# The first image's tile order, the row copies and the place of the centres in a class-centre smoothing kernel

## The edit

In the first image (and the first three steps of the second) odd blocks are transposed into `yt_ps`, which the second half does not need yet, and blocks 2 and 3 of a group are loaded into free parts of `blend`; in these steps TensorE transposes block i before it adds block i-1 to the sums. GpSimd copies the row numbers of the next block instead of those of the current one, in one copy instead of two (two are left in the step that writes the table). VectorE makes the centres at the end of the first step of an image; they stood before the maxima of that step.

```diff
         s_setup_pe = sem("s_setup_pe")
-        s_load = [sem(f"s_load{n}") for n in range(2)]
+        s_load = [sem(f"s_load{n}") for n in range(U)]
...
+        def alone(b, j, u):
+
+            return live(b, j, u, 0) and not live(b, j, u, CONV)
...
+        def stage_of(b, u):
+
+            if first_image(b) and u >= 2:
+                return blend[:, u].rearrange("p t c -> p (t c)").rearrange("p (k n) -> p k n", k=KC)
+            return stage[:, u % 2]
+
+        def xt_of(b, j, u):
+
+            if alone(b, j, u) and u % 2:
+                return yt_ps[:, :, :].rearrange("p k n -> p (k n)").rearrange("p (t c) -> p t c", t=T)
+            return xt_ps[:, :, :]
...
+        def rows_place(b, j, u):
+
+            return ring_group(b, j, 1) * U + u + 1 if u + 1 < U else ring_group(b, j, 2) * U
 
         @block.sync
...
-                    if behind(b, j, u, 2):
-                        sp.wait_ge(s_xt, done(i - 2))
-                    sp.dma_start(stage[:, u % 2], x_v[b, :, :, bass.ds((j * U + u) * PIX, PIX)]).then_inc(s_load[u % 2], 16)
+                    lag = U if first_image(b) else 2
+                    if behind(b, j, u, lag):
+                        sp.wait_ge(s_xt, done(i - lag))
...
+                    sp.dma_start(stage_of(b, u), x_v[b, :, :, bass.ds((j * U + u) * PIX, PIX)]).then_inc(s_load[u], 16)
...
-                if behind(b, j, u, GATHER + U):
-                    pool.wait_ge(s_gather[u], landed(T * (b * GROUPS + j - GROUPS) - 1))
-                    pool.wait_ge(s_yt, done(n - U, KC))
...
-                pool.wait_ge(s_index, done(n))
-                kept = index[:, bass.ds(ring_group(b, j, 1) * U + u, 1)].rearrange("p a t -> p (a t)")
-                nc.gpsimd.tensor_copy(rows[:, u, 0:T // 2], kept[:, 0:T // 2]).then_inc(s_rows[0], 1)
-                if fresh:
-                    pool.wait_ge(s_centre, b)
-                    pool.dma_start(table, centre[:, :]).then_inc(s_table, 16)
-                    pool.wait_ge(s_table, landed(b - 1))
-                nc.gpsimd.tensor_copy(rows[:, u, T // 2:T], kept[:, T // 2:T]).then_inc(s_rows[1], 1)
-                pool.wait_ge(s_const, 5)
-                pool.wait_ge(s_rows[0], done(n))
-                pool.wait_ge(s_rows[1], done(n))
...
+                if gathers:
+                    if behind(b, j, u, GATHER + 1):
+                        pool.wait_ge(s_rows, done(n, 2))
+
+                    if behind(b, j, u, GATHER + U):
+                        pool.wait_ge(s_yt, done(n - U, KC))
...
+                        pool.wait_ge(s_centre, b)
...
+                    if behind(b, j, u, ROWS + U):
+                        pool.wait_ge(s_gather[ahead], landed(T * ((b * GROUPS + j) - GROUPS + (u + 1) // U) - 1))
+                    else:
+                        pool.wait_ge(s_index, done(i - ROWS))
+                    kept = index[:, bass.ds(rows_place(b, j, u), 1)].rearrange("p a t -> p (a t)")
+                    if fresh:
+                        nc.gpsimd.tensor_copy(rows[:, ahead, 0:T // 2], kept[:, 0:T // 2]).then_inc(s_rows, 1)
+                        pool.wait_ge(s_const, 5)
+                        pool.dma_start(table, centre[:, :]).then_inc(s_table, 16)
+                        pool.wait_ge(s_table, landed(b - 1))
+                        nc.gpsimd.tensor_copy(rows[:, ahead, T // 2:T], kept[:, T // 2:T]).then_inc(s_rows, 1)
+                    else:
+                        nc.gpsimd.tensor_copy(rows[:, ahead, :], kept).then_inc(s_rows, 2)
...
-                if isinstance(j, int) and j == 0 and u == 0 and live(b, j, u, 1):
-
-                    dve.wait_ge(s_sum, done(i - 1))
...
-                    nc.vector.tensor_scalar(centre[:, :], sum_ps[:, 0:C], count[:, 1:2], None, ALU.mult).then_inc(s_centre, 1)
                 if live(b, j, u, 0):
...
                     last.then_inc(s_y, 1)
+                if isinstance(j, int) and j == 0 and u == 0 and live(b, j, u, 1):
+
+                    dve.wait_ge(s_sum, done(i - 1))
...
+                    nc.vector.tensor_scalar(centre[:, :], sum_ps[:, 0:C], count[:, 1:2], None, ALU.mult).then_inc(s_centre, 1)
...
-                if live(b, j, u, 1):
-                    first = isinstance(j, int) and j == 0 and u == 1
-                    if first and behind(b, j, u, BLOCKS):
-                        pe.wait_ge(s_centre, b)
-                    add_to_sums(i - 1, first)
+                if not alone(b, j, u):
+                    sums(b, j, u)
                 if live(b, j, u, 0):
-                    if behind(b, j, u, 1):
-                        pe.wait_ge(s_lo, done(i - 1))
+
+                    lag = 2 if alone(b, j, u) else 1
+                    if behind(b, j, u, lag):
+                        pe.wait_ge(s_lo, done(i - lag))
...
+                            last = nc.tensor.transpose(xt_of(b, j, u)[:, t, k * P:(k + 1) * P], stage_of(b, u)[:, k, t * P:(t + 1) * P],
...
                     last.then_inc(s_xt, 1)
+                if alone(b, j, u):
+                    sums(b, j, u)
```

More of the change, by code:

```diff
@@ L30, in centre_smoothing_conv_kernel @@
     TOTAL = B * BLOCKS
+    ROWS = BLOCKS - 1
     GATHER = BLOCKS
@@ L101, in centre_smoothing_conv_kernel @@
         s_table = sem("s_table")
-        s_rows = [sem(f"s_rows{n}") for n in range(2)]
+        s_rows = sem("s_rows")
         s_sim = sem("s_sim")
@@ L170, in nth, with first_image, before @@
             return b * BLOCKS + j * U + u
+        def alone(b, j, u):
+            return live(b, j, u, 0) and not live(b, j, u, CONV)
+        def first_image(b):
+            return isinstance(b, int) and b == 0
+        def stage_of(b, u):
[6 more added lines that the diff above has]
+            return xt_ps[:, :, :]
+        def before(b, j, u):
+            if u:
+                return b, j, u - 1
+            if isinstance(j, int) and j == 0:
+                return (b - 1 if isinstance(b, int) else b), GROUPS - 1, U - 1
+            return b, (j - 1 if isinstance(j, int) else j), U - 1
         def ring_group(b, j, ahead=0):
@@ L188, in step @@
                 if live(b, j, u, 0):
-                    if behind(b, j, u, 2):
-                        sp.wait_ge(s_xt, done(i - 2))
-                    sp.dma_start(stage[:, u % 2], x_v[b, :, :, bass.ds((j * U + u) * PIX, PIX)]).then_inc(s_load[u % 2], 16)
+                    lag = U if first_image(b) else 2
+                    if behind(b, j, u, lag):
+                        sp.wait_ge(s_xt, done(i - lag))
+                    elif u >= 2:
+                        sp.wait_ge(s_const, 5)
+                        sp.wait_ge(s_setup_pe, KC)
+                    sp.dma_start(stage_of(b, u), x_v[b, :, :, bass.ds((j * U + u) * PIX, PIX)]).then_inc(s_load[u], 16)
                 if live(b, j, u, STORE):
@@ L215, in step @@
             def step(b, j, u):
[L216 to L219, removed]
-                if behind(b, j, u, GATHER + U):
-                    pool.wait_ge(s_gather[u], landed(T * (b * GROUPS + j - GROUPS) - 1))
-                    pool.wait_ge(s_yt, done(n - U, KC))
-                if fresh and behind(b, j, u, GATHER + 1):
-                    pool.wait_ge(s_gather[U - 1], landed(T * GROUPS * (b - 1) - 1))
@@ L235, in step @@
-                nc.gpsimd.tensor_copy(rows[:, u, T // 2:T], kept[:, T // 2:T]).then_inc(s_rows[1], 1)
-                pool.wait_ge(s_const, 5)
-                pool.wait_ge(s_rows[0], done(n))
-                pool.wait_ge(s_rows[1], done(n))
[L239 to L242, removed]
+                i = nth(b, j, u)
@@ new lines, in step @@
+                n = i - GATHER
+                gathers = live(b, j, u, GATHER)
+                fresh = isinstance(j, int) and j == 0 and u == 0 and gathers
+                ahead = (u + 1) % U
+                if gathers:
[3 more added lines that the diff above has]
+                        pool.wait_ge(s_yt, done(n - U, KC))
+                    elif u >= 2:
+                        pool.wait_ge(s_xt, done(BLOCKS - U + u))
+                    if fresh:
+                        if behind(b, j, u, GATHER + 1):
+                            pool.wait_ge(s_gather[U - 1], landed(T * GROUPS * (b - 1) - 1))
+                        pool.wait_ge(s_centre, b)
@@ new lines, in step @@
+                if gathers and not behind(b, j, u, GATHER + 1):
+                    pool.wait_ge(s_index, 1)
+                    nc.gpsimd.tensor_copy(rows[:, 0, :], index[:, 0, :]).then_inc(s_rows, 2)
+                    pool.wait_ge(s_rows, 2)
+                if gathers:
+                    if behind(b, j, u, ROWS + U):
[3 more added lines that the diff above has]
+                    kept = index[:, bass.ds(rows_place(b, j, u), 1)].rearrange("p a t -> p (a t)")
+                    if fresh:
+                        nc.gpsimd.tensor_copy(rows[:, ahead, 0:T // 2], kept[:, 0:T // 2]).then_inc(s_rows, 1)
[5 more added lines that the diff above has]
```

(53 more changed lines are left out.)

## The program it belongs to

```python
# x: (16, 256, 128, 128); centroids: (80, 256); fc_w: (256, 256, 1, 1); all float32
sim = einsum('bchw,nc->bnhw', l2norm(x, axis=1), l2norm(centroids, axis=1))
idx = argmax(sim, axis=1)                      # a class per pixel
mask = one_hot(idx, 80, axis=1)
sum_x = einsum('bnhw,bchw->bnc', mask, x)
cent = sum_x / maximum(sum(mask), 1.0)         # a centre per image and class
delta = einsum('bnhw,bnc->bchw', mask, cent) - x
alpha = exp(-mean(square(delta), axis=1))
y = x + alpha * delta
out = relu(einsum('bchw,oc->bohw', y, fc_w) + fc_b)
```

## Baseline

| what | value |
|---|---|
| time, median of 3 runs | 3987.13 us (3980.22 to 3990.02) |
| time of the profiled execution, its span | 3984.23 us, 3982.4 us |
| busy: TensorE, VectorE, ScalarE, GpSimd | 96%, 92%, 79%, 64% of the span |
| first and last write of the centre table (16 in all) | 231.0 us, 3750.2 us |
| TensorE busy and granted clock, 100 to 140 us | 29.49 of 40 us, 0.80 |
| VectorE busy, 100 to 140 us | 18.79 of 40 us |
| TensorE and VectorE busy, 380 to 620 us | 237.73 and 233.39 of 240 us |
| TensorE and GpSimd busy, 3800 to 3900 us | 72.23 and 74.52 of 100 us |
| scores of a block (L443), over the whole span | 992.4 us in 512 blocks, 1.94 us each |
| first transposes of a block (L456) | 552.3 us in 512 blocks, 1.08 us each |

### Profiler output for the unedited kernel

The page is one execution under the profiler, slowest core; times in us unless marked ns, Lnnn a source line. Parts: engine busy times, 40 slices in busy tenths (PEclk is TensorE's granted clock), DMA queues, the critical chain, the costliest instruction groups (busy, mean ns, idle before and its releaser), DMA issues.

```text
span 3982.4 us, 97719 instructions
## 1 busy us (share of the span) xinstructions
PE 3827.0 (96%) x26630; PEld 3453.3 (87%) x26630; DVE 3675.0 (92%) x10810; ACT 3134.7 (79%) x8201; POOL 2560.0 (64%) x3097
## 2 busy tenths in 40 slices
PE   6789999999999999999999999999999999999976
PEld 6789899898988989898998989899898989989744
DVE  4479999999999999999999999999999999999865
ACT  3258888888888888888888888888888888888765
POOL 0046677776767666676766667576676757667676
PEclk8789999999999999999999999999999999999999
DMA  2246666666666666666666666666666766666544
GB/s 83 74 152 218 207 217 218 211 218 212 217 211 221 219 209 220 208 217 213 220 217 212 217 211 221 207 218 218 211 220 208 222 206 221 217 211 221 184 157 146
DMA packets 378264, 807.44 MB, mean 203 GB/s; under 512 B 49712, under 2 KB 50304, under 8 KB 378240
## 3 DMA queue, kind: packets, MB, share of 16 engines
q1 hardware_dynamic: 279168, 537.28, 43.2%
q0 software_dynamic: 99072, 269.88, 20.7%
HBM read 537.22 MB, written 269.75 MB: 203 GB/s over the span
## 4 chain that ended last, share of the span: by engine, by line
PE 83%; DVE 5%; issue 4%; POOL 3%; DMA 2%; ACT 2%; DVEq 0%; SPq 0%; POOLq 0%; ACTq 0%
PE conv_ps L468 20%; PE sim_ps L443 20%; PE xt_ps L456 11%; PE conv_ps L473 10%; PE yt_ps L434 10%; PE sum_bank L418 6%; PE sum_bank L420 6%; POOL blend L240 2%; DMA stage<-in_x_dram 2%; DVE x_lo L344 1%; ACT x_hi L295 1%; DVE blend L392 1%; DVE found L380 1%; DVE top L375 1%; DVE blend L351 0%
## 5 line engine op out<-in xcount | busy, mean ns | idle before, releaser
L240 POOL DMA_INDIRECT blend<-centre_table,rows x2048 | 2190.2, 1069 | 894.1 <-issue 467.7
L443 PE MATMUL sim_ps<-class_t,stage 128*128 128x80 f32 x8192 | 992.4, 275 | 6.2 <-DMA stage<-in_x_dram 2.8
L443 PEld LDWEIGHTS sim_ps<-class_t,stage 128*128 128x128 f32 x8192 | 967.7, 194 | 13.0 <-issue 11.8
L291 ACT ACTIVATE image<-xt_ps 128x1024 f32 (+1 forms) x512 | 525.6, 1027 | 499.1 <-PE xt_ps L456 497.8
L392 DVE SCALAR_TENSOR_TENSOR blend<-blend,alpha,image 128x256 f32<-128x256 f32 x2048 | 855.7, 478 | 27.5 <-ACT alpha L286 27.5
L281 ACT ACTIVATE square<-blend 128x256 bf16<-128x256 f32 x2048 | 829.9, 416 | 50.5 <-DVE blend L351 48.4
L468 PE MATMUL conv_ps<-y_hi,w_hi 128*128 128x512 f32 x2048 | 861.2, 420 | 8.6 <-ACT y_hi L276 8.6
L268 ACT ACTIVATE result<-conv_ps,bias 128x512 f32<-128x512 f32 x1024 | 648.0, 684 | 229.7 <-PE conv_ps L473 229.7
L468 PE MATMUL conv_ps<-y_hi,w_lo 128*128 128x512 f32 x2048 | 816.8, 399 | 0.0
L344 DVE TENSOR_TENSOR x_lo<-xt_ps,x_hi 128x1024 fp32r<-128x1024 f32 x512 | 623.3, 1217 | 103.4 <-ACT index L299 100.9
L351 DVE TENSOR_TENSOR blend<-blend,image 128x1024 f32<-128x1024 f32 x512 | 621.9, 1215 | 61.5 <-DMA blend<-centre_table,rows 60.9
(11 more groups left out here) (47 smaller groups left out, 3666.6 us busy)
## 6 DMA issues: line engine op xcount, KB each, us to landing
stage<-in_x_dram SPq DMA_DIRECT2D x512, 512.0 KB
out_dram<-result SPq DMA_DIRECT2D x512, 512.0 KB
blend<-centre_table,rows POOLq DMA_INDIRECT x2048
centre_table<-centre POOLq DMA_DIRECT2D x16, 80.0 KB, 2.0
blend<-in_L_conv_fc_w_dram SPq DMA_DIRECT2D x1, 256.0 KB, 2.7
blend<-in_L_conv_centroids_dram SPq DMA_DIRECT2D x1, 80.0 KB, 1.9
bias<-in_L_conv_fc_b_dram SPq DMA_DIRECT2D x1, 1.0 KB, 2.6
```

What stands on the lines that cost most here:

```text
L240: pool.indirect_dma_start(blend[:, u, t, :], None, table, bass.IndirectOffsetOnAxis(rows[:, u, t:t + 1], 0)).then_inc(s_gather[u], 16)
L443: last = nc.tensor.matmul(sim_ps[:, t, :], stage[:, u % 2, k, t * P:(t + 1) * P], class_t[:, k, :], start=(k == 0), stop=(k == KC - 1))
```

## Forecast, written ahead of the run

TensorE and VectorE bound the middle, no engine the first image, GpSimd's chain the stage after the last. The sum was 3987 - 87 - 22 + 25 = 3903 us, range 3862 to 3945.

## On the chip

The kernel needs nearly the same time, 0.24% less.

| | before | after |
|---|---|---|
| time, median of 20 runs each | 3987.28 us (3979.89 to 3993.80) | 3977.28 us (3975.05 to 3981.21) |
| ratio | | 0.9976, 95% interval 0.9970 to 0.9982 |
| profiled span | 3982.4 us | 3976.6 us |
| start to first table write | 231.0 us | 151.0 us |
| first to last table write, per image (15) | 234.6 us | 242.1 us |

The kernel became 10 us faster, a quarter of a per cent. The three stretches cut the span at the writes of the centre table, one per image. The first image gave 80.0 us and the stage after the last image 37.6 us; the 15 images between took back 3631.0 - 3519.2 = 111.8 us. Three large changes nearly cancel.

A forecast was written before the change was run, and what follows sets the result against it.

The forecast's parts named there:

- The boundaries: At 15 image boundaries: centres about 3.4 us later, less 0.78 us for the copies; 1.7 us lost at each, 25 us.
- Credit for the copies: At image boundaries: row copies made a step ahead take 0.78 us off what the first gathers lose.
- The first image: First image, no engine the bound: second tile and earlier transposes shorten the loop; 31 steps save 2.8 us each, 87 us.
- a loop of 4.3 us: First image after the change: time taken per step, with TensorE's own work put at 4.7 us or somewhat less.
- The turn of 7.09 us: First image before the change: one loop turn, x_hi to next x_hi, 110.04 - 102.95 us.
- After the last image: Last stage, GpSimd the chain: copies a step ahead drop the gathers' 0.78 us wait; 0.7 us a step, 22 us.
- the blending loop: After the last image, behind GpSimd's chain: claimed nearly as long, so 0.7 us a step was taken.
- The middle between boundaries: Middle images: TensorE and VectorE busy 237.73 and 233.39 of 240 us, no work taken from either; no gain expected.

## Afterwards

### Why the prediction was wrong

- **The boundaries, the step that failed.** The prediction forecast 3903 us and sized the later centres at 1.7 us an image, 25 us in all. They cost 8.4 us an image: with the centres put back before the maxima and all else as changed, the kernel took 3854.18 us instead of 3977.28, and the late centres alone in the kernel before took 4094.72 us. This is the main cause of the small gain: some 123 us lost at 15 boundaries, more than the 117.6 us that the two ends gave. What was left, 10 us, is near the 14 us that the rest of the change gave between the boundaries.
- **What the sizing missed.** The delay of the centres was read rightly: the prediction had about 3.4 us and the traces show 3.2. It said that no slack hides it, and then took only half. Three things came on top. First, the later table write is issued between the store and the load of the next step and lands after 3.5 us instead of 2.0; with that store and load held until the table had landed, it took 2.0 us again and the kernel took 3937.14 us. Second, the gathered rows come later: at the fourth image VectorE gets them 4.76 us after the last of a block's four gathers, and with the centres put back it starts 2.76 us after it without a wait. No run isolates what delays them. Third, the stall takes TensorE's clock down, as the next point tells. VectorE's wait for gathers grew by 6.4 us a boundary in all, and its idle time in the middle by 8.5. Lost turns aren't won back, for TensorE and VectorE are busy for 237.73 and 233.39 of 240 us.
- **The stall and the clock, which the prediction left out at the boundaries.** VectorE's late `y_lo` and blend hold TensorE up at each boundary (41.7 us in 14 waits and 49.0 us in 28). At the third image it stood idle for 2.45 us and, after 1.31 us of work, for 3.06 us; from 407 to 415 us its granted clock was then 0.50, and the scores of a block took 3.54 us instead of 1.91. So VectorE waited for the scores (23.7 us in 14 waits) and for the index copy behind them (13.3 us), which before were 1.4 and 0.8 us. A step earlier, at the full clock, the time from TensorE's first transpose of blended rows to the last score was 2.78 us; at that rate, as an estimate, these scores would have ended at 409.74 us, before VectorE came to them at 410.38. No run holds the clock up with the centres late. With the centres put back it stays at 1.00 behind every boundary.
- **Credit for the copies.** The prediction took 0.78 us off the boundary because the row numbers are copied a step earlier. In the step that writes the table two copies are still in GpSimd's program ahead of the gathers. Without the table write itself (2.14 us before, 3.86 after, from its issue to the copy behind it), the way from the end of the centres to the first gather was 1.67 us before and is 1.61 after, so hardly any of the credit was paid.
- **The first image: right, slightly smaller.** Predicted 87 us from a loop of 4.3 us; measured 80.0 us (first table write at 151.0 us instead of 231.0). The turns are shorter than predicted, but so were those before: from the first `x_hi` to that of the image's last block, 31 turns later, it is 209.2 us before and 128.4 after, 6.75 and 4.14 us a turn. The turn of 7.09 us from which the prediction counted was longer than the mean.
- **The clock in the first image.** In the first image TensorE is busy for 37.73 instead of 29.49 of 40 us, from 100 to 140 us, and its granted clock is 1.00 instead of 0.80, which is the upper of its levels, 2.4 GHz, all through that stretch. The Trainium skill says in "TensorE: Matmul & The Clock Gate", Part 1: The HAM clock gate, that the default state is throttled and activity releases the throttle; this trace agrees (0.80 to 1.00 as the idle time went). Over the whole execution the mean granted clock stayed at 0.98 (0.982 before, 0.981 after), for the boundaries lost about what the first image gained; with the centres put back it is 0.997.
- **After the last image: mechanism right, 22 us predicted and 37.6 us measured.** A block took 6.5 to 6.8 us of GpSimd before and 5.44 after. From the end of its last gather to the start of the next block's first it was 1.30 us and is 0.36; the prediction counted 0.7 us a block, as it took the blending loop to be nearly as long, but a block passed every 5.44 us. The four gathers of a block together also became shorter (5.24 and 5.51 us in two blocks before, 5.09 and 5.07 in two after). The place of the centres isn't the cause: with the late centres alone in the kernel before this stage took 233.4 us, and with them put back and all else as changed 194.8. No run isolates the copies, but no other part of the change acts after the last image.
- **The middle between boundaries.** The prediction expected no gain. With the centres put back an image takes 233.7 us against 234.6, so the rest of the change gives 0.9 us an image, 14 us in 15. No run shows which part of it.
- **The sum in the profiles:** -80.0 - 37.6 - 14.1 + 15 x 8.4 = -5.7 us, where the spans differ by 3976.6 - 3982.4 = -5.8 us.

### What to carry to other kernels

Before a result is moved to the end of a step, follow the chain that hangs on it across engines to its last consumer: here centres, table write, gathers and blend took some 14 us from one VectorE instruction to another two steps later, about the whole distance, so 3 us of order on one engine cost 8 in all. Where two engines are both nearly always busy, charge such a wait in full rather than halve it, and look for its echo: here the stall of VectorE left TensorE idle, its granted clock fell from 1.00 to 0.50, and VectorE waited a second time. When a change gives and takes in different stages, cut the span at a marker that both kernels have, such as the table writes, and compare piece by piece: -80, +112 and -38 us say far more than -10.

### What the runs showed of the hardware

- A DMA write of 80 KB to the table took 2.0 us to landing when it was issued ahead of a 512 KB store and a 512 KB load, and 3.5 us when it was issued 0.18 us behind the store and 0.46 us ahead of the load, although it came from another engine's queue. Issued 0.21 us ahead of the store, with the late centres alone in the kernel before, it took 2.6 us. The Trainium skill says in "DMA: Bandwidth & Descriptors", section "Issuing engines are not separate DMA queues", that transfers issued by different engines run on the same 16 DMA engines and interleave; the run with the store held (2.0 us) agrees.
- TensorE's granted clock was 1.00 before it idled for 2.45 and 3.06 us with 1.31 us of matmuls between, and 0.50 for the 8 us after that (407 to 415 us), with the engine busy throughout them. The 16 score matmuls of a block took 3.54 us at that level and 1.91 at the upper one. The mean of the 16 us behind each of 14 such stalls was 0.57 to 0.81; where the stalls didn't come it was 1.00.
- GpSimd waited 0.78 us between a copy of row numbers and a gather that reads them. A gather that follows a copy of other row numbers starts 0.16 us after it. The 0.62 us between them is more than the copies' own time (0.2 to 0.4 us).
